# Scores carried in the rows of the second mixture, norm and gate worked out by its experts, square roots on ACT, and a new order

### Which function is being tuned?

```python
x = x + 0.5 * ffn0(layernorm(x))          # first dense layer, 8 experts, gelu
x = x + attn0(layernorm(x))               # conv, pooled q and k, gelu MLP
x = x + 0.5 * ffn0(layernorm(x))          # second dense layer
x = x + 0.5 * ffn1(layernorm(x))          # first 16-expert mixture
x = x + attn1(layernorm(x))               # recurrence state = a*state + u_b, then a norm
x = x + 0.5 * ffn1(layernorm(x))          # second 16-expert mixture
# ffn1:
logits = tokens @ gate_w.T; probs = softmax(logits); expert = argmax(probs)
location = cumsum(onehot(expert)) - 1; mask = onehot(expert) * (location < 320)
h = relu(dispatch(tokens, mask) @ w1[e]); y = h @ w2[e]; ans = probs[expert] * y
```

### What does the change do?

1. The routing of both 16-expert mixtures does no statistics of its own any more. The centred logits minus their maximum are written into 16 further columns of X (rows grow from 132 to 148 values, 528 to 592 bytes) and are sent with the row. Each expert computes, for its 320 rows, mean, variance and reciprocal root (`estat`, `epow`, `enm`), then the Exp of the 16 carried values with the root as scale and their sum (`egexp`), and the gate from it (`egate`). `qexp` and `q2` are gone, and so are the 16 `ppow`, `peps`, `pnm` and `pstat` of these chunks.
2. In the first dense layer and in the recurrence the reciprocal root is an ACT Sqrt followed by a DVE reciprocal (`pstd`+`pinv`, `rstd`+`rinv`, `rstd2`+`rinv2`) in place of a DVE addition and a POOL power. Attention and second dense layer keep the powers.
3. The order of every engine is new, and so is the list of `warm` matmuls (66 in place of 51). POOL's order has `home.0` to `home.3` ahead of `send.28`. Some semaphores are shared, the ring XI has 12 buffers in place of 16, and the empty rows of both expert buffers are filled from one tile read repeatedly.

```diff
-R_R, R_M, R_G, R_ID, ROW = 128, 129, 130, 131, 132
+R_R, R_M, R_ID, ROW, ROWX = 128, 129, 131, 132, 148
...
+                    D = X[:, c * CT:(c + 1) * CT, ROW:ROWX]
...
-                elif stage == "q2":
...
-                    DVE.wait_ge(sem("qexp"), i + 1)
-                    e.reciprocal(half, den).then_inc(sem("q2"), 1)
...
+                elif stage == "estat":
...
+                    for b, (_, n) in enumerate(BL):
+                        r = e.bn_stats(raw[0:n, 6 * b:6 * b + 6], xe[0:n, b, 0:P])
...
+                    for b, (_, n) in enumerate(BL):
+                        r = e.bn_aggr(mean[0:n, 2 * b:2 * b + 2], raw[0:n, 6 * b:6 * b + 6])
...
+                    e.tensor_scalar(se(i, 24), mean.rearrange("p (j s) -> p j s", s=2)[:, :, 1], EPS, None, ALU.add).then_inc(s, 1)
+                elif stage == "enm":
...
+                    e.scalar_tensor_tensor(out=se(i, 30), in0=SE[:, o:o + 6].rearrange("p (j s) -> p j s", s=2)[:, :, 0], scalar=-1.0,
+                                           in1=se(i, 27), op0=ALU.mult, op1=ALU.mult).then_inc(sem("enm"), 1)
+                elif stage == "egate":
...
+                    e.reciprocal(se(i, 36), se(i, 33)).then_inc(sem("egate"), 1)
...
+                    e.tensor_scalar(se(i, 39), se(i, 36), 0.5, None, ALU.mult).then_inc(sem("egate"), 1)
...
+                elif stage == "rinv":
+                    sm = SMA[0][i % NA]
+                    DVE.wait_ge(sem("rstd"), i + 1)
+                    e.reciprocal(sm[:, 4:8], sm[:, 16:20]).then_inc(sem("rinv"), 1)
...
-                elif stage == "qexp":
...
+                elif stage == "egexp":
...
+                    for b, (o, n) in enumerate(BL):
+                        d = xe[0:n, b, ROW:ROWX]
+                        r = e.activation(d, d, ACT.Exp, scale=se(i, 27)[0:n, b:b + 1], accum_out=se(i, 33)[0:n, b:b + 1])
...
                 elif stage == "enorm":
                     xe = XE[i % NXE]
-                    ACTE.wait_ge(sem(f"xe{i % NXE}"), 2 * turns(i, NXE))
+                    ACTE.wait_ge(sem("enm"), i + 1)
...
+                elif stage == "rstd":
...
+                    e.activation(sm[:, 16:20], sm[:, 24:32].rearrange("p (j s) -> p j s", s=2)[:, :, 1], ACT.Sqrt, bias=EP[:, 0:1]).then_inc(sem("rstd"), 1)
+                elif stage == "rstd2":
...
+                    e.activation(sm[:, 16:20], sm[:, 0:4], ACT.Sqrt, scale=1.0 / P, bias=EP[:, 0:1]).then_inc(sem("rstd2"), 1)
...
+                elif stage == "epow":
+                    POOL.wait_ge(sem("estat"), 3 * (i + 1))
+                    power(se(i, 27), se(i, 24)).then_inc(sem("epow"), 1)
...
-                elif stage == "rpow":
...
-                elif stage == "rpow2":
```

More of the change, by code:

```diff
@@ L62 @@
 BW = max(map(len, BATCH))
-LAST = TILE0[4] - 1
+NBS = sum(b[0] < NC for b in BATCH)
 NHS, NYE = 5, 3
[L68 to L78, removed]
-FILL_AFTER = [("aout", n) for n in (1, 2, 3, 3, 4, 4)] + [("edown", n) for n in (2, 4, 6, 8)]
+FILL_AFTER = [("aout", n) for n in (1, 2, 3, 3, 4, 4)] + [("edown", n) for n in (2, 4, 6, 8)]
+WARM = [
+    ("q1", 24, 512, "tile"),
+    ("q3", 6, 512, "tile"),
+    ("q3", 8, 512, "tile"),
+    ("q3", 10, 512, "tile"),
+    ("issued", 10, 512, "tile"),
+    ("q1", 44, 512, "tile"),
+    ("q3", 12, 512, "tile"),
+    ("q3", 14, 512, "tile"),
+    ("q3", 16, 512, "tile"),
+    ("issued", 21, 512, "tile"),
+    ("issued", 22, 512, "tile"),
+    ("issued", 22, 512, "tile"),
+    ("issued", 23, 512, "tile"),
+    ("issued", 24, 512, "tile"),
+    ("issued", 25, 512, "tile"),
+    ("issued", 25, 512, "tile"),
+    ("issued", 26, 512, "tile"),
+    ("issued", 27, 512, "tile"),
+    ("issued", 28, 512, "tile"),
+    ("issued", 28, 512, "tile"),
+    ("issued", 29, 512, "tile"),
+    ("issued", 30, 512, "tile"),
+    ("issued", 31, 512, "tile"),
+    ("issued", 31, 512, "tile"),
+    ("issued", 32, 512, "tile"),
+    ("issued", 32, 512, "tile"),
+    ("issued", 32, 512, "tile"),
+    ("issued", 32, 512, "tile"),
+    ("issued", 32, 512, "tile"),
+    ("estat", 1, 512, "tile"),
+    ("estat", 3, 512, "tile"),
+    ("estat", 6, 512, "tile"),
+    ("issued", 76, 512, "down"),
+    ("eout", 31, 512, "down"),
+    ("issued", 77, 512, "down"),
+    ("issued", 78, 512, "down"),
+    ("issued", 79, 512, "down"),
+    ("issued", 79, 512, "down"),
+    ("issued", 80, 512, "down"),
+    ("issued", 80, 512, "down"),
+    ("issued", 80, 512, "down"),
+    ("issued", 80, 512, "down"),
+    ("issued", 80, 512, "down"),
+    ("rstat", 1, 512, "down"),
+    ("rstd", 1, 512, "down"),
+    ("rxb", 1, 512, "down"),
+    ("rinv", 1, 512, "down"),
+    ("qrank", 16, 512, "ring"),
+    ("q3", 32, 512, 47),
+    ("issued", 105, 512, 47),
+    ("issued", 106, 512, 47),
+    ("issued", 107, 512, 47),
+    ("issued", 107, 512, 47),
+    ("issued", 108, 512, 47),
+    ("issued", 109, 512, 47),
+    ("issued", 110, 512, 47),
+    ("issued", 110, 512, 47),
+    ("issued", 111, 512, 47),
+    ("issued", 112, 512, 47),
+    ("issued", 112, 512, 47),
+    ("issued", 112, 512, 47),
+    ("issued", 112, 512, 47),
+    ("issued", 112, 512, 47),
+    ("estat", 49, 512, 47),
+    ("estat", 51, 512, 47),
+    ("estat", 54, 512, 47),
+]
@@ L87 @@
[L87 to L94, removed]
@@ new lines @@
+egexp.25 erela.48 enorm.26 egexp.26 erela.49 erela.50 erela.51 erela.52 erela.53 enorm.27 egexp.27 enorm.28 egexp.28 erela.54 erela.55 enorm.29
+egexp.29 erela.56 erela.57 enorm.30 egexp.30 erela.58 erela.59 enorm.31 egexp.31 erela.60 erela.61 erela.62 erela.63""",
+    "pool": """
+send.0 send.1 send.2 send.3 send.4 send.5 send.6 send.7 send.8 send.9 send.10 send.11 send.12 send.13 send.14 send.15 send.16 send.17 send.18 send.19
+send.20 send.21 send.22 send.23 send.24 send.25 send.26 send.27 home.0 home.1 home.2 home.3 send.28 send.29 send.30 send.31 home.4 home.5 home.6 home.7
@@ L222 @@
+send.114 send.115 send.116 send.117 send.118 send.119 send.120 send.121 send.122 send.123 send.124 send.125 send.126 send.127 epow.16 epow.17 epow.18
+epow.19 epow.20 epow.21 ehome.16 ehome.17 epow.22 ehome.18 epow.23 ehome.19 epow.24 ehome.20 epow.25 ehome.21 epow.26 ehome.22 ehome.23 epow.27
+ehome.24 epow.28 epow.29 ehome.25 ehome.26 epow.30 ehome.27 epow.31 ehome.28 ehome.29 ehome.30 ehome.31""",
 }
@@ L245, in ring_of @@
         return None
-    if stage == "warm" and i == WARM_SENDS2:
+    if stage == "warm" and WARM[i][3] == "ring":
         return "recur"
@@ L399, in build @@
         xs0 = [dram(f"xs0_{g}", ROOM[g] * P, ROW) for g in range(4)]
-        xs1 = [dram(f"xs1_{m}", E1 * REACH, ROW) for m in range(2)]
+        xs1 = [dram(f"xs1_{m}", E1 * REACH, ROWX) for m in range(2)]
         y = [dram(f"y_{i}", NT * P, P) for i in range(2)]
@@ L428, in batch_x, with se, wait_r, variances @@
             return X[:, c * CT:(c + n) * CT, col]
+        def se(i, col):
+            o = i % NXE * 42 + col
+            return SE[:, o:o + 3]
+        def wait_r(lane, b):
+            lane.wait_ge(*((sem("pinv"), b + 1) if b < NBS else (sem("ppow"), b - NBS + 1)))
+        def variances(b):
+            n = len(BATCH[b]) * CT
+            return SMP[b % NSM][:, BW * CT:BW * CT + 2 * n].rearrange("p (j s) -> p j s", s=2)[:, :, 1]
         def row(col):
@@ L459, in wait_home, with home_again @@
             lane.wait_ge(sem(f"home{t % NHS}"), turns(t, NHS))
+        def home_again(q):
+            k = q % NYE
+            return sem(f"home{k}"), 16 * len(range(k, TILE0[4], NHS)) + 48 * (q // NYE + 1)
         def wait_scattered(lane, g):
@@ L595, in pe_program @@
                     wait_x(PE, k)
-                    turn(take("pturn", i), X[:, (k % NC) * CT:(k % NC + 1) * CT, :], sem("pturn"))
+                    turn(take("pturn", i), X[:, (k % NC) * CT:(k % NC + 1) * CT, 0:P], sem("pturn"))
                 elif stage == "pscore":
@@ L605, in pe_program @@
                     k0 = BATCH[BOF[i]][0]
+                    if i == k0 and p == 1:
+                        PE.wait_ge(sem("aout"), BATCH[BOF[i]][-1] % NC + 1)
                     b = (take("pscore", i) if i == k0 >= NC else bank("pscore", k0))[:, (i - k0) * CT * en:(i - k0 + 1) * CT * en]
@@ L615, in pe_program @@
                     PE.wait_ge(sem("tri"), 1)
-                    PE.wait_ge(sem("one"), 1)
+                    PE.wait_ge(sem("zero"), 3)
                     b = take("rrank", i)
@@ L748, in pe_program @@
                     else:
-                        b = take("warm", i) if i == WARM_SENDS2 else bank("warm", WARM_SENDS2)
-                    if name:
-                        PE.wait_ge(sem(name), n)
+                        b = take("warm", i) if at == "ring" else bank("warm", at)
+                    PE.wait_ge(sem(name), n)
                     e.matmul(b[:, F - w:F], ident, MT[:, 0:w], start=True, stop=True)
@@ L803, in dve_program @@
             e.memset(ZB[:, :, R_ID].bitcast(U32), NOBODY).then_inc(sem("zero"), 1)
-            e.memset(ONE[:, :], 1.0).then_inc(sem("one"), 1)
```

(108 more changed lines are left out.)

358 lines of the change are left out of this document (190 added, 168 removed).

### What does the profiler show before the change?

One profiled execution on the slowest core, in us unless ns is written; L12 is line 12 of the kernel. 1 busy time (PEld: TensorE's weight loads), 2 busy tenths in 40 slices (PEclk: granted clock), 3 DMA queues, 4 the chain that ended last, 5 costly groups with the idle time before them and its releaser, 6 DMA issues.

```text
span 782.1 us, 13675 instructions
## 1 busy us (share of the span) xinstructions
PE 644.6 (82%) x3742; PEld 505.3 (65%) x3742; DVE 432.1 (55%) x1670; ACT 334.9 (43%) x989; POOL 388.0 (50%) x386
## 2 busy tenths in 40 slices
PE   5443999996999967993999767899998955799986
PEld 5433998885667944893998643467654744467754
DVE  5621566539896687461457633255546978235543
ACT  2111567445668235441556722344414643244330
POOL 1675454445213076146446666155564577515545
PEclk9975999997999899997999978999999977789999
DMA  8652574542024221343577224367533112225410
GB/s 328 233 186 67 168 227 144 159 140 82 1 95 136 70 88 53 82 143 94 151 209 209 71 73 149 84 187 213 162 117 111 52 58 63 82 77 149 122 34 13
DMA packets 75259, 95.41 MB, mean 122 GB/s; under 512 B 12659, under 2 KB 51482, under 8 KB 74929
## 3 DMA queue, kind: packets, MB, share of 16 engines
q1 hardware_dynamic: 63664, 75.77, 33.3%
q0 software_dynamic: 10112, 14.55, 5.6%
q10 hardware_dynamic: 1408, 4.21, 1.5%
HBM read 66.24 MB, written 33.64 MB: 128 GB/s over the span
## 4 chain that ended last, share of the span: by engine, by line
PE 59%; issue 12%; DVE 9%; another core or an unknown queue 8%; POOL 4%; DMA 3%; ACT 3%; SPq 1%; ACTq 0%; DVEq 0%; POOLq 0%
PE ps L651 10%; PE ps L659 9%; PE ps L731 9%; PE ps L724 9%; PE ps L706 3%; PE ps L608 3%; PE ps L699 3%; PE ps L673 3%; PE ps L569 3%; POOL xs L1297 3%; PE ps L714 2%; PE ps L641 2%; PE ps L738 1%; PE ps L765 1%
## 5 line engine op out<-in xcount | busy, mean ns | idle before, releaser
L1206 ACT ACTIVATE ht<-ps,CL 128x128 f32<-128x128 f32 x368 | 104.4, 374 | 129.9 <-PE ps L651 91.5
L1297 POOL DMA_INDIRECT xs<-X,IDX x128 | 126.7, 990 | 56.1 <-issue 41.3
L1301 POOL DMA_INDIRECT y<-yt,xi x92 | 90.5, 984 | 103.2 <-DVE yt L990 75.7
L651 PE MATMUL ps<-xt,w1s 128*128 128x128 f32 x736 | 100.9, 287 | 20.0 <-DVE yt L990 14.0
L659 PE MATMUL ps<-W,ht 128*128 x736 | 101.3, 285 | 9.2 <-ACT ht L1206 5.2
L651 PEld LDWEIGHTS ps<-xt,w1s 128*128 128x128 f32 x736 | 92.9, 201 | 22.8 <-issue 19.2
L659 PEld LDWEIGHTS ps<-W,ht 128*128 128x128 f32 x736 | 91.4, 197 | 15.2 <-issue 14.6
L1294 POOL TENSOR_TENSOR sma<-sma,MH 128x4 f32<-128x4 f32 (+1 forms) x40 | 49.2, 1233 | 78.5 <-DVE sma L782 65.6
L1263 ACT ACTIVATE hb<-ps 128x320 f32<-128x320 f32 x64 | 27.9, 438 | 78.4 <-PE ps L724 68.2
L990 DVE SCALAR_TENSOR_TENSOR yt<-ps,xb 128x128 f32<-128x128 f32 x92 | 26.5, 290 | 63.2 <-PE ps L659 29.3
L752 PE MATMUL ps<-MT,KC 128*128 128x512 f32 (+2 forms) x102 | 51.4, 627 | 5.4 <-DMA xs<-X,IDX 1.3
(11 more groups left out here) (155 smaller groups left out, 1281.7 us busy)
## 6 DMA issues: line engine op xcount, KB each, us to landing
w1s<-in_w SPq DMA_DIRECT2D x92, 256.0 KB
W<-in_w1x SPq DMA_DIRECT2D x17, 512.0 KB
wx<-in_w1x SPq DMA_DIRECT2D x15, 512.0 KB
X<-y SPq DMA_DIRECT2D x24, 256.0 KB
xi<-xs SPq DMA_DIRECT2D x92, 66.0 KB
xs<-ZB SPq DMA_DIRECT2D x32, 165.0 KB, 3.0
x<-xs SPq DMA_DIRECT2D x22, 132.0 KB
X<-in_x SPq DMA_DIRECT2D x8, 264.0 KB
```

The costliest lines, as they stand in the source:

```text
L651: r = e.matmul(ps[TILE_BANKS[i % n]][:, c * P:(c + 1) * P], W1[i % NW1][:, c * P:(c + 1) * P], XTT[i % NX][:, :], start=True, stop=True)
L1206: r = e.activation(HT[i % NHT][:, c, :], ps[TILE_BANKS[i % len(TILE_BANKS)]][:, c * P:(c + 1) * P], ACT.Gelu, bias=CL[:, bass.ds(r0 * 4 + ...
L1297: return e.indirect_dma_start(dst, bass.IndirectOffsetOnAxis(ap=IDX[:, n:n + 1], axis=0), X[:, n, :], None, bounds_check=hi, oob_is_err=Fa ...
L1301: return e.indirect_dma_start(dst, bass.IndirectOffsetOnAxis(ap=ix, axis=0), src, None, bounds_check=NT * P - 1, oob_is_err=False, engine_ ...
```

### How long did it take before?

| what | value |
|---|---|
| time, median of 3 runs | 783.41 us (782.87 to 784.66) |
| profiled execution: its time, span of the trace | 783.4 us, 782.1 us |
| busy in the span: PE, DVE, ACT, POOL | 644.6, 432.1, 334.9, 388.0 us |
| chain that ended last, by engine | PE 59%, issue 12%, DVE 9%, unknown queue 8%, POOL 4%, DMA 3%, ACT 3% |
| granted TensorE clock, mean | 0.924 of full speed |

### Faster or slower?

New time over old: 1.0272, so slower.

| what | value |
|---|---|
| time, median of 10 runs | 805.4 us (801.3 to 810.5); before, in the same series, 784.5 us |
| ratio to before | 1.0272, interval 1.0239 to 1.0304 |
| profiled execution | span 801.5 us (before: 782.1) |

Forecast was 773 us (761 to 784). Ratios are of fast runs alone (a slow run is over 1.5% above the fastest of its kernel); two of the ten runs with the experts' statistics left out, the profiled one among them, were slow. First the busy times of the page after: over the whole span POOL did little less than before (388.0 us) and DVE did more (432.1 before).

A forecast was written before the change was run, and what follows sets the result against it. It took PE-bound stages and two routing stretches to end the time, the change working in the second kind and paying in the first. Sum: 783.4 - 11 - 6 + 6 + 2 = 774, less 1 for order: 773 us, range 761 to 784.

The forecast's parts named there:

- Steady state has room: DVE 68 of 84, I allow 2 us for late evictions: Expert phases: DVE gains about 1.6 us per expert, 42.31 becoming 68 of 84 us; 2 us added for late evictions.
- The strongest way to the other side: Expert phases: DVE statistics bursts ahead of relus hold PE 0.7 us per 32 experts, 22 us, giving 792; slower overall 0.11.
- 3 us more at the head of each expert phase: Start of both expert phases: statistics, power and mean product before the first norm add 1.3 + 1.3 + 0.4 us, twice.
- 11 us less in the recurrence: Recurrence: powers leave POOL, routing statistics leave DVE; the 32 sends shrink by at most 16 us, 11 taken.
- 6 us less in the tail of the second dense layer: Second dense layer's tail: seven table loads and eight Exp groups leave ACT, three powers leave the final sends; 6 us saved.
- 0 us in the first half: First half: faster roots are offset by four stores placed ahead of its last sends, net 0.
- what I gave the new order: Whole kernel: the new order was credited with 1 us less, from 774 to 773 us.

### Why was the prediction wrong?

**The main cause.** The kernel became 2.7% slower (805.4 us against 784.5) because in the first expert phase rows land late, DVE now waits for them ahead of PE's evictions, and PE stops. The phase's body, from its first to its last store, grew from 78.9 to 97.2 us. Two parts of the change make this together.

- The statistics of each expert are in DVE's fixed order ahead of the relus of earlier experts, so a late row load holds up work that doesn't need it.
- The fills of empty rows, now of 320 small pieces each, are issued by SP among the row loads. The load of expert 6, right behind a fill, was used 5.73 us after its issue, and with the fills moved away 2.86.

With the fills moved behind all loads the body was 83.9 us and the kernel 793.3; with the statistics left out and the fills in place, 83.9 and 787.2; with the new form of the fills alone in the kernel before, 80.6 and 783.0 (781.8 beside it). In that last one a row load was used 6.53 us after its issue and ACT waited 4.66 us for it, but PE only 0.42: on ACT nothing that PE needed at once stood behind the wait. Fills without the statistics, or statistics without fills between the loads, leave the phase some 13 us shorter than both together. With each fill just behind the row loads that it had stood ahead of, the body was 90.9 us and the kernel 794.9.

Of the 13.4 us that moving the fills took off the body, PE's standing still makes 8.7 (12.4 us idle, 3.7 with the fills moved) and its clock the rest: the same 325 matmuls kept it busy for 84.8 us, and for 80.2 with the fills moved. More buffers did not help: with eight in place of six the kernel took 801.2 us and the load of expert 6 was issued at the same time, since it stands in SP's order behind a weight load and a fill that wait for PE.

How much of the lateness is SP's new order is open. The old order too had two of the four fills directly ahead of a row load, and with the new form of the fills rows were late in it; the old form in the new order was not run. An order with the statistics behind the relus was not run either.

On the fill: the Trainium skill, "DMA: Bandwidth & Descriptors", section "Queues, rings and completion order", says that SP owns one row of rings, and that on each DMA engine descriptors are consumed in ring order. The trace fits it, with 5.73 us behind a fill against 2.86 without; how much of the delay is the queue and how much bandwidth no run here separates.

**"Steady state has room: DVE 68 of 84, I allow 2 us for late evictions"** is the step that failed: it took DVE's spare time for proof that the new statistics would not hold up PE. DVE was busy less than that (62.98 of 110 us), yet the conclusion did not follow: a share of busy time says nothing on where in a fixed order a wait for a transfer stands. The allowance of 2 us measured 18.4 us, 13 by the above. The other 5 remain without the fills as well as without the statistics. With the fills moved, 2.8 us of them are PE's work, at a clock of 1.00: 325 matmuls in the body in place of 317, since part of expert 1's second product stands behind the first store in the new order and stood ahead of it before. The other 2.2 us are standing still (3.7 us in place of 1.5), whose cause was not tested.

**The strongest way to the other side**, bursts of statistics ahead of the relus that hold PE 0.7 us for each of 32 experts, 792 us in all, was named nearly rightly: relus held up on DVE, PE stopped. Its reason was wrong. Not bursts of DVE work hold PE: the last 16 experts have the same statistics and no fills and cost 0.7 us more than before. It was a wait, and in one phase only. Its sum is off too: 773 us and 22 more, less the 2 already allowed, are 793.

**PE's clock** fell after such a stop: from 574 to 582 us the granted clock was 0.61, from 574 to 578 it was 0.50, the lower of the two levels (1.2 in place of 2.4 GHz), right after PE had stood for 3.5 us; pairs of matmuls took 1.40 us there, 0.70 elsewhere. With the fills moved away the phase kept 1.00. This share, about 4.6 of the 13.4 us, was not in the forecast.

**3 us more at the head of each expert phase** for statistics, power and mean product ahead of the first norm: the size came out, 2.8 and 2.9 from the last send to the first store, but not from these terms. With all three left out the heads were still 19.6 and 22.8 us, where the kernel before has 17.8 and 20.6 and the changed kernel 20.6 and 23.5. So they account for about 1.0 and 0.7 us, hardly more than the spread between runs that keep them (20.3 to 21.2 and 22.4 to 24.1). What makes the rest was not tested; the table load of 1.28 us for the Exp, now in each head (505.52 and 701.44), is one candidate. The match is luck.

**11 us less in the recurrence**, from powers and routing statistics that leave POOL and DVE so that the 32 sends close up: near in size, 9.4 measured, wrong in the way. From first to last the sends took 55.4 us before and 52.3 after, 3.1 less; the other 6.3 came ahead of the first send (32.9 us after the last store before, 26.5 now), for which nothing was forecast. The working took 24 powers to lie between the sends; only 11 did, and 13 ran ahead of the first. With them gone, POOL waited 13.1 us between the sends for indices from DVE. POOL's pace was not what spaced the sends any more.

**6 us less in the tail of the second dense layer**, from table loads and Exp groups off ACT: mostly missed. All seven loads left the stretch and ACT's busy time went from 33.63 to 19.11 us of 52. From the last send ahead of that layer to its last store it gave 3.8 us (152.0 to 148.2). Then 4.8 us went again, as 25 sends in place of 22 stand behind the last store (three sends are 3.8 us), and where three powers (3.1 us) and one wait of 2.85 had stood among them there were now waits for indices of 2.4 and 4.6 us. On the price of a load the Trainium skill, "ScalarE: Activation LUTs", section "What ACT_TABLE_LOAD costs", has about 1.28 us and a drain of about 1.38 in addition. The trace agrees with the first, and not with the second: between an activation that ended at 418.14 and the next, which began at 419.46, stood only a load of 1.28 us.

**0 us in the first half**: missed, its first layer was 5.1 us longer. I had counted the four stores put ahead of the last sends at their issue cost, 1.27 us each. But each also waits for its tile: POOL stood 3.96 and 3.60 us, and the last send went from 68.6 to 81.2 us. With these stores put behind the sends it was issued at 65.2 and the layer ended at 173.8 again. Whether the kernel gains by it is open (799.2 us, 1.026, interval 1.0188 to 1.0332).

In sum, of the 30 us between forecast and profile about 17 lie in the first experts, 5 in the first layer, 5 from there to the first mixture's last send (6 forecast, 1.1 got), 2 in the recurrence and 1 in what I gave the new order.

### What carries over to other kernels?

When work that needs a transfer moves to another engine, the wait for the transfer moves with it: look at what stands behind it in that engine's fixed order, and put it where the data has surely landed, or leave the wait on an engine with nothing urgent behind it. The second was measured here (a row 6.53 us after its issue cost PE 0.42 us when ACT waited for it); the first was not run. A bulk transfer is best queued behind the small loads that the next steps need, not ahead of them, and more buffers don't help while the queue's order times the loads. Count a store in an order by when its data is ready, not by its issue cost.

### What did the runs show of the hardware?

- A row load of 185 KB queued right behind four fills of 185 KB each was used 5.73 us after its issue (with a weight load of 512 KB between them, in another order, 6.02 us), with the fills elsewhere after 2.86.
- In the first expert phase SP took 2.75 to 3.06 us to issue four fills of 320 pieces of 592 bytes, 1.95 to 2.30 for four of 32 pieces of 5280 bytes; with many fills in a row, at 253.67 us in the kernel after, four of the first kind took 4.64. That the pieces became ten times as many cost the kernel before nothing measurable (ratio 1.0018), though a row load behind them was used after 6.53 us in place of 2.99.
- Copy, Identity, Relu and Square ran in both traces with no table load of their own, apart from one ahead of the first Copy at 2.6 us; in the kernel after, the Sqrt of the recurrence cost one load (1.28 us) and the Exp of each expert phase one.
